# A wavelet step on eight cores: wide stationary operands in more products, and channel products in another place

### What is the reference?

```python
def reference(x, h):                     # x: (4, 256, 256, 256) float32, h: 8 taps
    v = groupnorm(x, groups=32, eps=1e-5)   # over rows, columns and 8 channels
    h0 = h[::-1]; h1 = sign * h             # sign alternates
    for axis in (1, 2, 3):                  # rows, columns, channels
        s, w = split(v, 2, axis)            # low and high half
        # wrap around, put zeros between the samples, filter, add
        v = corr_valid(up(s), h0) + corr_valid(up(w), h1)
    return x + v
```

### Which lines change?

Ranges 3 and 4 of the row and column products of units 0 to 5 in batches 0 to 2 were made in halves; they are now made with whole tiles, as ranges 0 to 2 were. Unit 0 of batch 0 keeps its halves in ranges 3 and 4, and so do units 6 and 7 and the last batch in what they had. Channel ranges 0 and 1 of unit n + 2, which stood behind range 3 and range 4 of unit n, now stand behind range 2; channel ranges 2 to 4 stay behind range 4.

```diff
-BEHIND = ((), (), (), (0,), (1, 2, 3, 4))
+BEHIND = ((), (), (0, 1), (), (2, 3, 4))
...
             def in_halves(b, n, j):
 
-                return b + 1 == B or (b, n) == (B - 2, STRIPS - 2) or j >= (2 if n + 1 == STRIPS else 3)
+                if b + 1 == B or (b, n) == (B - 2, STRIPS - 2):
+                    return True
+                return j >= (2 if n + 1 == STRIPS else RANGES if n + 2 < STRIPS and (b, n) != (0, 0) else 3)
```

### What does the profiler show before the change?

How to read it: one execution, slowest core, us unless ns; L and a number is a source line. 1 busy time by engine, 2 the same in 40 slices (tenths; PEclk the granted TensorE clock), 3 DMA queues, 4 the chain that set the end, 5 groups by cost and what they waited for, 6 DMA issues and landing times.

```text
span 414.2 us, 14497 instructions; the slowest of 8 cores (405.6 to 414.2 us)
## 1 busy us (share of the span) xinstructions
PE 356.5 (86%) x6116; PEld 343.9 (83%) x6116; DVE 242.8 (59%) x535; ACT 178.7 (43%) x356; POOL 37.5 (9%) x62
## 2 busy tenths in 40 slices
PE   0000999999999989999998999979998989999995
PEld 0000988999999989999998999869997989999995
DVE  2689746898655519783658439575558513333343
ACT  0010034444447474344447464424446475455470
POOL 0000322000000130000000130000000130000000
PEclk9999999999999999999999999999999999999998
DMA  7999999999999999999999999999997657555626
GB/s 201 321 338 335 319 330 322 323 306 301 319 324 282 313 319 329 307 300 338 281 337 310 347 288 326 319 312 359 300 329 289 191 196 280 218 205 207 207 104 203
DMA packets 17920, 119.43 MB, mean 288 GB/s; under 512 B 2496, under 2 KB 3008, under 8 KB 6976
## 3 DMA queue, kind: packets, MB, share of 16 engines
q1 hardware_dynamic: 13392, 86.01, 68.0%
q0 software_dynamic: 4464, 32.51, 19.3%
HBM read 84.95 MB, written 33.55 MB: 286 GB/s over the span
## 4 chain that ended last, share of the span: by engine, by line
PE 57%; DMA 23%; SPq 7%; DVE 6%; issue 4%; POOL 1%; ACT 1%; DVEq 0%; ACTq 0%; POOLq 0%
PE ps_hw L428 37%; PE ps_c L402 19%; DMA x_ring<-x 16%; DMA masks_sb<-masks 4%; SPq L286 3%; DMA out<-resid 3%; DVE records L536 3%; SPq L288 2%; DVE resid L667 2%; ACT z L496 1%; SPq L293 0%; DVE sums L573 0%; PE ps_stat L370 0%; SPq L294 0%; POOL taps_sb L334 0%
## 5 line engine op out<-in xcount | busy, mean ns | idle before, releaser
L428 PE MATMUL ps_hw<-m_hw,z 128*64 128x112 f32 (+1 forms) x3212 | 231.0, 265 | 7.3 <-DVE resid L667 4.5
L496 ACT ACTIVATE z<-ps_c 64x448 f32<-64x448 f32 (+1 forms) x310 | 157.1, 507 | 166.4 <-PE ps_c L402 162.8
L428 PEld LDWEIGHTS ps_hw<-m_hw,z 128*64 128x64 f32 (+1 forms) x3212 | 214.4, 152 | 13.7 <-DVE resid L667 6.0
L667 DVE TENSOR_TENSOR resid<-ps_hw,resid 128x496 f32<-128x496 f32 (+2 forms) x160 | 98.7, 617 | 99.0 <-PE ps_hw L428 90.4
L536 DVE BATCH_NORM_STATS2 records<-x_ring 128x6 f32<-128x512 f32 (+1 forms) x192 | 114.3, 636 | 51.0 <-DMA x_ring<-x 50.8
L402 PE MATMUL ps_c<-mc_full,x_ring 115*64 115x96 f32 x2816 | 135.8, 247 | 4.1 <-issue 2.6
L402 PEld LDWEIGHTS ps_c<-mc_full,x_ring 115*64 115x64 f32 x2816 | 123.4, 137 | 9.2 <-ACT z L496 4.6
L362 POOL DMA_DIRECT2D out<-resid x31 | 16.7, 537 | 278.6 <-DVE resid L671 278.6
L370 PE MATMUL ps_stat<-shares,ones 128*128 128x18 f32 (+1 forms) x16 | 3.2, 282 | 30.1 <-DVE shares L578 30.1
L370 PEld LDWEIGHTS ps_stat<-shares,ones 128*128 128x128 f32 x16 | 2.6, 204 | 30.7 <-issue 30.2
L353 POOL COPY stash<-z 64x768 f32<-64x768 f32 (+1 forms) x20 | 17.3, 864 | 42.0 <-ACT z L496 42.0
(11 more groups left out here) (27 smaller groups left out, 24.3 us busy)
## 6 DMA issues: line engine op xcount, KB each, us to landing
resid<-resid_in SPq DMA_DIRECT2D x32, 1024.0 KB, 17.4
out<-resid POOLq DMA_DIRECT2D x31, 1024.0 KB, 12.5
x_ring<-x SPq DMA_DIRECT2D x18, 1408.0 KB, 18.5
x_ring<-x SPq DMA_DIRECT2D x6, 896.0 KB, 17.9
x_ring<-x SPq DMA_DIRECT2D x8, 640.0 KB, 19.8
x_extra<-extra SPq DMA_DIRECT2D x4, 1200.0 KB, 25.0
x_ring<-x SPq DMA_DIRECT2D x6, 768.0 KB, 18.8
x_ring<-x SPq DMA_DIRECT2D x8, 512.0 KB, 22.4
```

Of the source, the lines that this page charges most:

```text
L428: mm = nc.tensor.matmul(ps_hw[g % BANKS_HW][at:at + step, i * OWN:i * OWN + N1], z[:, FIRST[j] + i, at:at + step], m_hw[:, (n + 1) % 2, :] ...
L496: ins = nc.scalar.activation(to[:, :, q, :], src[q * 64:q * 64 + 64, 0:n * CO].rearrange("p (n c) -> p n c", c=CO), ACT.Copy)
L667: ins = nc.vector.tensor_tensor(r, src[:, 0:size], r, ALU.add)
```

### How long did it take before?

| | before |
|---|---|
| time, median of 3 | 416.36 us (413.67 to 416.91) |
| the profiled execution | 415.74 us, span 414.2 us on the slowest core (405.6 to 414.2 us) |
| TensorE busy, matmul | 356.5 us, 86% |
| VectorE busy | 242.8 us, 59% |
| ScalarE busy | 178.7 us, 43% |
| bytes moved by DMA | 119.43 MB, mean 288 GB/s |
| chain that ended last | TensorE 57%, DMA 23%, SyncE's queue 7%, VectorE 6% |

### Faster or slower?

Change in run time: +0.63%.

The changed kernel takes 417.44 us (median of 10 runs, 415.82 to 423.72), the kernel before 415.14 us (10 runs on the same chip, 413.67 to 417.18). The ratio is 1.0063, 95% interval 1.0036 to 1.0089: slower by 2.3 us, clear of noise and under 1%. The ratio leaves out the run of 423.72 us, in which the chip was in a slower state.

What follows compares the result with a forecast made beforehand. The prediction took TensorE to bound the first three batches, with the DMA queues close behind. Of 9.3 us added, 6 us would be absorbed, leaving 3.3 us more: 419.7 us, 80% range 414.5 to 424.5.

Steps and rivals of the forecast that it cites:

- What bounds the kernel: First three batches: TensorE sets the pace, closely followed by the DMA queues; units of batch 1 follow every 10.94 us.
- The price of the wide products: Row and column products, ranges 3 and 4: 0.58 us more per unit, 9.9 us of TensorE over 17 units.
- the first unit waits for x anyway: Start of batch 0: the first unit or so waits for x, which leaves about 9.3 us of added time.
- 120 ns per wide and 48 ns per narrow instruction: Six-tile range of row and column products: 12 wide instructions take 1.44 us against 1.15 us for 24 narrow.
- The order of the channel products: Moving channel ranges 0 and 1 changes no work; their products ran without a gap before, so it was given nothing.
- What is taken up: TensorE's waits for transfers, sums and additions, plus x loads landing sooner after issue, absorb 6 us in all.
- The strongest way to the other side: If transfers are the true limit, spreading x loads shrinks two transfer waits by some 4 us; kernel takes 412.5 us.

### Why was the prediction right in its sum and where its steps missed?

The main cause of the measured outcome: the change adds 0.50 us of TensorE time per unit, 8.1 us in all, and most of it falls where TensorE stood waiting before. The slowest core, where TensorE had waited 6.9 us for additions, lost all of these waits, and the kernel became 2.3 us slower (415.14 to 417.44 us). The forecast was 3.3 us more, on a base of 416.36 us from three runs; that base was 1.2 us above the median of ten runs, so about half of the 2.3 us between 419.7 and 417.44 us lies in the base.

The stretch from unit 1 of batch 0 to the start of the last batch, read from the traces of all eight cores in the two profiled executions, shows the account (the added work is the sum of the changed stages at their shortest in each kernel):

```
mean of 8 cores, us                                     before   after
start of unit 1 of batch 0                                73.1    73.3
start of the last batch's row/column products            335.6   338.5
stretch between                                          262.5   265.2   (+2.7)
the 17 units without any wait: added                                      +8.1
waits for additions in the stretch                         3.5     0.0   (-3.5)
gaps at the instruction stream's blocks                    3.3     2.7   (-0.6)
```

8.1 us are added and 2.7 us arrive, so 5.4 us were taken up: 3.5 us from waits for additions, 0.6 us from gaps that are read as waits for instructions. The clock gives a little more. In the stretch the traces before have three pieces of 3.4 us at half the clock, on cores 5, 6 and 7, each at the end of a wait of TensorE of 2.1 to 3.8 us or up to 1.6 us behind it; the traces after have one, on core 2, behind a wait of 1.9 us. A piece costs up to 1.7 us, so two fewer are an estimated 0.4 us in the mean of eight cores. Some 0.9 us is left over.

- **What bounds the kernel.** The prediction had TensorE first with the transfers close behind. This held: the chain of waits went from 57% TensorE and 23% transfers to 84% and 6%, and the first six units of batch 1 follow one another without a wait on all eight cores of the changed kernel (68.87 us on each; before 65.9 to 68.5 us).
- **The price of the wide products.** The forecast was 0.58 us a unit, 9.9 us over 17 units, of which it left 9.3 us, as the first unit waits for x anyway. Measured were 0.50 us and 8.1 us; the first wide unit grew by only 0.19 us (11.25 to 11.44 us at its shortest), so that step held. The term was put together from 120 ns per wide and 48 ns per narrow instruction, and that was mis-sized on two sides. Part of what was charged to the wide form is paid at a change of form. 40 wide instructions take 4.65 us and 24 take 2.86 us, so one more costs 1.79/16 = 112 ns and each block 0.17 us on top. 40 channel instructions take 1.80 us behind wide products and 1.65 us behind narrow ones (in the kernel before, from 140.87 us on). So the width itself costs 24 x 112 ns - 2 x 1.15 us = 0.39 us a unit, and the two further changes of width in each unit cost 0.32 us, of which the forecast's 120 ns held only 24 x 8 ns = 0.19 us: 0.71 us together, as measured with the old order. That the whole came near 0.58 us is luck: the new order took 0.20 us off again. The Trainium skill, page "TensorEngine Tiling (Array Packing)", section "Key Properties", says that a change of tiling mode drains TensorE. The 0.15 to 0.17 us agree with that.
- **The order of the channel products.** "Changes no work, so I give it nothing" was right for the time and wrong for TensorE. Alone it makes a unit 0.20 us shorter (10.74 against 10.94 us), and with the old order the wide products cost 0.71 us a unit, not 0.50. With the order alone the kernel took 421.39 us against 421.89 us, ratio 0.9977 (0.9933 to 1.0020), and had 6.9 us of waits for additions per core, 3.4 us more than the trace of the kernel before. This is just what TensorE saved, but the two traces are of different chips, so that the saving became waits is not shown beyond that.
- **What is taken up.** The forecast of 6 us was near the measured 5.4 us, but its reason was incomplete. It named waits for sums, additions and x. Those are real: on the slowest core x loads landed after 13.3 us instead of 18.5 us, VectorE's wait for x fell from 42.2 to 22.5 us in the mean of the cores, and adding 0.50 us a unit by making six narrow products twice, with no wide form, moved the time by only 0.31% (-0.08 to 0.70%). It did not name the unexplained gaps, read here as waits for instructions, nor the clock behind a wait. With the residual loads of both kernels cut from 2048 to 256 columns, the waits for additions went to 0.2 us per core, and of the 8.1 us added 6.4 us arrived in the mean core of the profiled pair, against 2.7 us with all loads. That shows the transfers as what made room for most of the cost. The kernel before still lost 3.0 us per core to the gaps there, and the changed one 1.8 us. In the times of the slowest core the change cost 3.7 us there (four runs of each kernel), and 5.3 us in the mean of all cores and runs.
- **The slowest core.** The forecast was made on one core. The mean core lost 3.0 us and the slowest 1.6 us in the profiled executions, since cores that hardly waited had little to take the added work up: core 2, with 1.7 us of waits for additions, went from 405.6 to 414.5 us. On the slowest core the stretch grew by 1.3 us only (265.2 to 266.5 us): 6.9 us of waits for additions went, and the unexplained gaps grew from 2.6 to 4.0 us.
- **The strongest way to the other side**, that slower pace frees the transfers and gives 412.5 us, did not come about. Its mechanism did: the waits for transfers went. But removing all of them gives back no more than they had cost, less than the 8.1 us.

What stays open: the 0.9 us that no row accounts for, how the part taken up divides on the slowest core of the runs without a trace, as another core is the slowest from run to run, and why with all products in halves these gaps come to 24 to 36 us per core, where the kernel before has 3.3 us.

### What carries over to other kernels?

When TensorE and the transfers run at nearly the same pace, read a change of TensorE's work on every core: here one core with few waits lost 8.9 us and one with many lost nothing, and a saving of 3.4 us on TensorE could not be seen in the time. Look at gaps that the profile leaves unexplained, too, and count whether they stand a fixed number of instructions apart; if they do, fewer and longer instructions may be worth something, even where each of them is dearer: with all products in halves the gaps came to 24 to 36 us per core. Keep blocks of one stationary width together, as each change of width cost 0.15 us or more here.

### What did the runs show of the hardware?

- TensorE seems to wait for its own instructions. With all row and column products in halves it waited 24 to 36 us per core with nothing in the profile to explain it, always at the same place in a block of 256 instructions and, on the slowest core, until 1.1 to 1.6 us after a packet of the instruction queue, and the kernel took 436.35 us against 422.12 us (ratio 1.0347, 1.0285 to 1.0408) with less TensorE work. A part of this is the clock, 0.982 in the mean of its cores and runs against 0.994: an estimated 5 us, (0.994 - 0.982) x 429 us. The Trainium skill, page "Runtime: NRT & Kernel Launch", section "Instruction fetch mechanics", says that instructions are refilled in blocks of 256 and that crossing a boundary is mostly hidden. The 256 agree with the trace. That it is hidden agrees in one stretch and not in another: at a DMA share of 0.60 TensorE was busy for 49.44 of 50 us, at 0.95 for 87% of the time. That the share decides it is not shown, as the kernel before had 3.3 us of such gaps per core with full queues and 3.0 us with a share of 0.78 to 0.85.
- TensorE ran at half its clock for 3.4 us behind some of its waits (over the eight cores three times in the stretch of the kernel before, once in that of the kernel after, behind waits of 1.9 to 3.8 us). On core 5 of the kernel before TensorE waited 3.8 us for an addition, and between 268 and 282 us its granted clock was 0.88.
- Wide products cost more than two halves here. Six tiles as 24 narrow instructions take 1.15 us, as 12 wide ones behind narrow ones 1.52 us (the wide products alone in the old order).
- The same kernel takes 415.14 us beside the changed kernel, 421.89 us beside four of the experiments and 422.12 us beside the other two, on other chips, up to 1.7% more. What makes the difference is not shown. A ratio is against runs beside it and is not touched by that.
